# Gate and out projections as seven quarter products, and the down projection's weight sums made by GpSimd at each use

**Profile.** How to read it: one execution, slowest core, us unless ns; L and a number is a source line. 1 busy time by engine, 2 the same in 40 slices (tenths; PEclk the granted TensorE clock), 3 DMA queues, 4 the chain that set the end, 5 groups by cost and what they waited for, 6 DMA issues and landing times.

```text
span 3861.4 us, 43649 instructions; the slowest of 8 cores (3844.7 to 3861.4 us)
## 1 busy us (share of the span) xinstructions
PE 3801.3 (98%) x16704; PEld 3155.5 (82%) x16704; DVE 1345.5 (35%) x1846; ACT 532.1 (14%) x901; POOL 190.5 (5%) x165
## 2 busy tenths in 40 slices
PE   7999999999999999999999999999999999999999
PEld 5888788888888888888885688887788877888888
DVE  5323454333442334432342322442224312342222
ACT  1101121021210212100110100120011200111001
POOL 1344410000000000000000000000000000000000
PEclk9999999999999999999999999999999999999999
DMA  6655543533335333343463234445334533334332
GB/s 203 224 221 216 222 181 136 191 131 136 151 131 190 131 139 153 126 160 139 177 176 109 71 153 158 164 152 197 131 126 169 205 138 126 147 145 174 152 152 115
DMA packets 85546, 609.77 MB, mean 158 GB/s; under 512 B 8160, under 2 KB 13408, under 8 KB 48480
## 3 DMA queue, kind: packets, MB, share of 16 engines
q1 hardware_dynamic: 71488, 530.88, 37.6%
q0 software_dynamic: 4608, 58.72, 3.6%
q10 hardware_dynamic: 9248, 17.39, 1.3%
HBM read 520.98 MB, written 85.98 MB: 157 GB/s over the span
## 4 chain that ended last, share of the span: by engine, by line
PE 92%; issue 2%; DMA 2%; DVE 1%; POOL 1%; POOLq 1%; DVEq 0%; ACT 0%; ACTq 0%; SPq 0%
PE ps L484 77%; PE ps L446 5%; PE ps L466 5%; PE ps L437 2%; DVE pool L747 1%; DMA pool<-wz_r 1%; PE ps L458 1%; DMA pool<-w1s 1%; DMA pool<-w2s 0%; PE ps L521 0%; PE ps L533 0%; POOL pool L409 0%; POOLq L408 0%; POOL pool L406 0%; POOLq L405 0%
## 5 line engine op out<-in xcount | busy, mean ns | idle before, releaser
L484 PE MATMUL ps<-pool 128*128 128x256 f32 (+2 forms) x14336 | 3166.4, 382 | 18.2 <-POOL pool L409 13.7
L484 PEld LDWEIGHTS ps<-pool 128*128 128x128 f32 x14336 | 2712.3, 189 | 472.5 <-issue 34.9
L747 DVE TENSOR_TENSOR pool<-ps,pool 128x512 f32<-128x512 f32 (+2 forms) x924 | 655.5, 709 | 2234.6 <-PE ps L484 2074.2
L747 DVE TENSOR_TENSOR pool<-pool 128x528 f32<-128x528 f32 (+2 forms) x692 | 519.4, 751 | 155.7 <-ACT pool L578 98.5
L578 ACT ACTIVATE pool<-pool,smalls_s 128x256 f32<-128x256 f32 (+5 forms) x448 | 243.3, 543 | 532.5 <-DVE pool L747 510.4
L446 PE MATMUL ps<-pool 128*128 128x264 f32 (+2 forms) x1024 | 227.8, 382 | 10.5 <-DMA pool<-wz_r 10.5
L446 PEld LDWEIGHTS ps<-pool 128*128 128x128 f32 x1024 | 195.6, 191 | 39.6 <-issue 11.5
L466 PE MATMUL ps<-pool 128*128 128x512 f32 x512 | 222.9, 592 | 0.3 <-DVE pool L747 0.3
L578 ACT ACTIVATE pool<-ps 128x512 f32<-128x512 f32 (+4 forms) x104 | 59.4, 571 | 1137.9 <-PE ps L484 923.1
L466 PEld LDWEIGHTS ps<-pool 128*128 128x128 f32 x512 | 97.1, 190 | 115.5 <-issue 114.4
L578 ACT ACTIVATE pool<-ps,smalls_s 128x256 f32<-128x256 f32 (+5 forms) x160 | 83.1, 520 | 706.3 <-PE ps L484 402.0
(11 more groups left out here) (35 smaller groups left out, 289.9 us busy)
## 6 DMA issues: line engine op xcount, KB each, us to landing
pool<-w_sc SPq DMA_DIRECT2D x224, 1792.0 KB, 11.1
w_sc<-pool POOLq DMA_DIRECT2D x32, 1792.0 KB, 7.6
pool<-w1s SPq DMA_DIRECT2D x16, 1024.0 KB, 8.2
pool<-w2s SPq DMA_DIRECT2D x16, 1024.0 KB, 8.1
pool<-wz_r SPq DMA_DIRECT2D x32, 512.0 KB, 8.2
pool<-ow_r SPq DMA_DIRECT2D x32, 512.0 KB, 5.3
pool<-gate_sc ACTq DMA_DIRECT2D x16, 512.0 KB, 8.5
pool<-x_sc SPq DMA_DIRECT2D x4, 2048.0 KB, 10.2
```

Of the source, the lines that this page charges most:

```text
L484: mm = e.matmul(PS[:, BANK[p] + i, :n], pv(O_W + (2 * (s % 2) + i) * WS + which + k * 128, 128), moving(off_b, off_t, operand, k, n), star ...
L747: return e.tensor_tensor(out=out, in0=a, in1=b, op=op)
```

**Starting point.**

- median of 3 runs: 3867.52 us
- the profiled execution: 3863.18 us
- its span (slowest core): 3861.4 us
- PE busy: 3801.3 us (98%)
- DVE busy: 1345.5 us (35%)
- ACT busy: 532.1 us (14%)
- POOL busy: 190.5 us (5%), all in the first group
- PE's share of the chain of waits: 92%
- weights of a down block, `pool<-w2s`, 1024 KB: 8.1 us to landing
- whole blocks, `pool<-w_sc`, 1792 KB: 11.1 us to landing

**Computes.**

```python
x = x + 0.5 * ffn(layernorm(x))        # 1024 -> 4096 -> 1024, exact gelu
x = x + attn(layernorm(x))
x = x + 0.5 * ffn(layernorm(x))

def attn(T):                           # T: [4, 4096, 1024]
    Tn = T / sqrt(mean(T * T) + EPS) * norm_scale
    x, z = split(Tn @ in_w.T + in_b)   # in_w: [2048, 1024]
    gate = sigmoid(z)                  # the gate projection is 1024 x 1024
    xc = pointwise(depthwise_conv3(x))
    y = (ssm_f(xc) + ssm_b(xc)) * gate # 64 states each way, one scan over the sequence
    return T + y @ out_w.T + out_b     # the out projection is 1024 x 1024
```

**Change tried.** The gate projection (z) and the out projection (ow) are done as the feed-forward products are: two pairs of output tiles per group, each with seven quarter products, their weights in blocks through the pair buffers, their sums made and stored by GpSimd at first use and loaded whole afterwards. VectorE makes the operand differences for them. The gates are collected in the buffer of the hidden layer and stored from there; the out projection's results are added to x in place, with the bias added first by ScalarE. Groups of the second pass are taken in another order, so that the first of them needs gates of the second and third group only. For the down projection GpSimd makes the sums at every use (the list MADE), and only the 1024 KB of the weights themselves are loaded; nothing of it is stored.

```diff
-GROUPS = [(0, 530), (530, 1058), (1058, 1586), (1586, 2114), (1536, 2048), (1024, 1536), (512, 1024), (0, 512)]
+GROUPS = [(0, 530), (530, 1058), (1058, 1586), (1586, 2114), (1024, 1536), (1536, 2048), (512, 1024), (0, 512)]
...
-def between_passes():
-    g, q = NP - 1, NP
...
+def z_in(q, t):
+
+    return q - 1 if 0 < q < NP - 1 and t == 7 else None
+
+
+def ow_in(q, t):
+
+    return q + 1 if NP < q < NQ - 1 and t == 7 else None
+
+
+def pairs():
+
+    for q in range(NQ):
+        for t in range(16):
+            yield ("up" if t % 4 < 2 else "down", q, t)
+            for i in range(2):
+                if z_in(q, t) is not None:
+                    yield ("z", z_in(q, t), i)
+                if ow_in(q, t) is not None:
+                    yield ("ow", ow_in(q, t), i)
+        if q == NP - 1:
+            for kind, g in (("z", q - 1), ("z", q), ("ow", NP), ("ow", NP + 1)):
+                yield from [(kind, g, 0), (kind, g, 1)]
+
+
...
+FIRST = [s for s, pair in enumerate(PAIRS) if first_use(*pair)]
+
+MADE = [s for s, pair in enumerate(PAIRS) if s in FIRST or pair[0] == "down"]
...
                 for p in range(2):
                     n = 2 * (s % 2) + p
-                    if q == 0:
-                        if s >= 2:
-                            e.wait_ge(w_out[n], 16 * (s // 2))
-                        e.dma_start(out=pv(O_W + n * WS, 2048), in_=src[c, 2 * (t % 2) + p]).then_inc(w_in[n], 16)
+                    if s - 2 in FIRST:
+                        e.wait_ge(w_out[n], 16 * sum(1 for f in FIRST if f <= s - 2 and f % 2 == s % 2))
+                    if s in MADE:
+                        at = 2 * (i % 2) + p
+                        src = {"z": ap_wz, "ow": ap_ow}[kind][at] if kind in ("z", "ow") else \
+                            (ap_w1 if kind == "up" else ap_w2)[i // 4, at]
+                        e.dma_start(out=pv(O_W + n * WS, 2048), in_=src).then_inc(w_in[n], 16)
                     else:
-                        if s < 18:
-                            e.wait_ge(w_out[n], 16 * 8)
-                        e.dma_start(out=pv(O_W + n * WS, WS), in_=ap_wsc[t, p]).then_inc(w_in[n], 16)
+                        e.dma_start(out=pv(O_W + n * WS, WS), in_=ap_wsc[number, p]).then_inc(w_in[n], 16)
 
...
-            for n in range(32):
-                a = lambda which: pv(O_W + (n % 4) * WS + which, 512)
-                e.wait_ge(w_in[n % 4], 16 * (n // 4 + 1))
-                e.tensor_tensor(out=a(S1), in0=a(A21), in1=a(A22), op=ALU.add)
-                e.drain()
-                e.tensor_tensor(out=a(S2), in0=a(S1), in1=a(A11), op=ALU.subtract)
-                e.tensor_tensor(out=a(S3), in0=a(A11), in1=a(A21), op=ALU.subtract)
-                e.drain()
-                e.tensor_tensor(out=a(S4), in0=a(A12), in1=a(S2), op=ALU.subtract).then_inc(combined, 1)
-                e.wait_ge(combined, n + 1)
-                e.dma_start(out=ap_wsc[n // 2, n % 2], in_=pv(O_W + (n % 4) * WS, WS)).then_inc(w_out[n % 4], 16)
+            for f, s in enumerate(MADE):
+                kind, q, i = PAIRS[s]
+                number = {"up": i, "down": i, "z": 16 + i, "ow": 18 + i}[kind]
+                for p in range(2):
+                    n = 2 * (s % 2) + p
+                    a = lambda which: pv(O_W + n * WS + which, 512)
+                    e.wait_ge(w_in[n], 16 * (s // 2 + 1))
+                    e.tensor_tensor(out=a(S1), in0=a(A21), in1=a(A22), op=ALU.add)
+                    e.drain()
+                    e.tensor_tensor(out=a(S2), in0=a(S1), in1=a(A11), op=ALU.subtract)
+                    e.tensor_tensor(out=a(S3), in0=a(A11), in1=a(A21), op=ALU.subtract)
+                    e.drain()
+                    e.tensor_tensor(out=a(S4), in0=a(A12), in1=a(S2), op=ALU.subtract).then_inc(combined, 1)
+                    if s not in FIRST:
+                        continue
+                    e.wait_ge(combined, 2 * f + p + 1)
+                    e.dma_start(out=ap_wsc[number, p], in_=pv(O_W + n * WS, WS)).then_inc(w_out[n], 16)
 
 
...
-            def z_tile(g, m):
-                w, b, n = side(), aux_bank["z", g, m], zhalf(g)
-                e.wait_ge(tn_ok, DC * (g + 1))
-                for h in range(2):
-                    for k in range(DC):
-                        mm = e.matmul(PS[:, b + h, :n], pv(w + k * 128, 128), tn(g, k, h * n, n),
-                                      start=k == 0, stop=k == DC - 1)
-                mm.then_inc(aux_mm, 1)
 
...
-            def ow_tile(q, m):
-                w, b, n = side(), aux_bank["ow", q, m], 2 * half(q)
-                e.wait_ge(yg, max(yg_count[q, j] for j in range(4)))
-                for k in range(DC):
-                    mm = e.matmul(PS[:, b, :n], pv(w + k * 128, 128), pv(yg_place(q) + k * 512, n),
-                                  start=k == 0, stop=k == DC - 1)
-                mm.then_inc(aux_mm, 1)
-
...
+            def seven(kind, q, i, between=()):
+
+                s, n = PAIR_NO[kind, q, i], zhalf(q) if kind == "z" else half(q)
+                e.wait_ge(w_in[2 * (s % 2)], 16 * (s // 2 + 1))
+                e.wait_ge(w_in[2 * (s % 2) + 1], 16 * (s // 2 + 1))
+                for j, p in enumerate(ORDER):
+                    operand_there(p, kind, q, i)
+                    if p == 6 and s in MADE:
+                        e.wait_ge(combined, 2 * MADE.index(s) + 2)
+                    banks_free(p, s, kind, q, i)
+                    product(p, s, kind, q, n)
+                    for at, what in between:
+                        if at == j + 1:
+                            aux(what)
 
...
+            def store_gates(g, i):
+                a, n = GROUPS[g][0], zhalf(g)
+                e.wait_ge(gate_ok, 8 * (2 * g + i) + 8)
+                for m in (2 * i, 4 + 2 * i):
+                    e.dma_start(out=ap_gsc[m:m + 2, :, a:a + 2 * n].rearrange("m p t -> p m t"),
+                                in_=blocks(O_H, GW, m, 2, 0, 2 * n)).then_inc(gate_out[i], 16)
+
+            def z_pair(g, i):
+                copied("z", g, i)
+                through("z", g, i, ("11", "22", "12", "21"))
+                store_gates(g, i)
+
...
+            def combine(b, t, which, done):
+
+                for j in which:
+                    x, y = {0: (b(0, 1), b(0, 0)), 1: (b(1, 1), t(0)), 2: (b(1, 1), b(0, 1)), 3: (b(1, 0), t(1))}[j]
+                    tt(t(j), x, y, ALU.subtract).then_inc(done, 1)
...
+            def combine_tn(g, which):
+                n, (off, stride) = zhalf(g), zt_place(g)
+                combine(lambda k, h: blocks(tn_place(g), GW + 2, 4 * k, 4, 2 + h * n, n),
+                        lambda j: blocks(off, stride, 4 * j, 4, 0, n), which, zt_ok)
+
+            def combine_yg(q, which):
+                combine(lambda k, h: blocks(yg_place(q), 512, 4 * k, 4, h * 256, 256),
+                        lambda j: blocks(O_HT, HW, 4 * j, 4, 0, 256), which, yt_ok)
 
...
-            def attended(q, m):
-                if m == 0:
-                    e.wait_ge(x_in[q % 2], 16 * (q // 2 + 1))
-                aux_done(e, "ow", q, m)
-                stt(xk(q, m), PS[:, aux_bank["ow", q, m], :2 * half(q)], sc(SOUTB + m), xk(q, m),
-                    ALU.add, ALU.add).then_inc(x3_ok, 1)
+            def quarter(kind, q, i, step):
+
+                u, n, f = index(kind, q, i), zhalf(q) if kind == "z" else half(q), 2 * (i % 2)
+                h12, h21, h22 = tiles(O_H, f, 2, 1, n), tiles(O_H, 4 + f, 2, 0, n), tiles(O_H, 4 + f, 2, 1, n)
+                if step == 1:
+                    e.wait_ge(cp_of[kind], u + 1)
+                e.wait_ge(mm_of[kind], 7 * u + {1: 2, 2: 3, 3: 5, 4: 6, 5: 7}[step])
+                to, b, x = {1: (h12, 2, h21), 2: (h22, 4, h21), 3: (h22, 2, h22), 4: (h12, 4, h12), 5: (h21, 2, h21)}[step]
+                tt(to, pair(b, n), x, ALU.add).then_inc(ev_of[kind], 1)
+
+            def added(kind, q, i, step):
+
+                u, n, f = index(kind, q, i), half(q), 2 * (i % 2)
+                x = O_XB[q % 2]
+                x11, x12 = tiles(x, f, 2, 0, n), tiles(x, f, 2, 1, n)
+                x21, x22 = tiles(x, 4 + f, 2, 0, n), tiles(x, 4 + f, 2, 1, n)
+                if step == 1:
+                    e.wait_ge(*((doubled, DC * (q + 1)) if kind == "down" else (biased, DC * (q - NP + 1))))
+                e.wait_ge(mm_of[kind], 7 * u + step)
+                b = {1: 0, 2: 2, 3: 4, 4: 0, 5: 2, 6: 4, 7: 2}[step]
+                for to in {1: (x21, x22, x12), 2: (x12,), 3: (x22,), 4: (x11,), 5: (x22,), 6: (x12,), 7: (x21,)}[step]:
+                    tt(to, pair(b, n), to, ALU.add).then_inc(ev_of[kind], 1)
 
...
                 if q == NP - 1:
...
+                    seven("z", q - 1, 0, [(5, ("mean", LN2_LAST)), (7, ("msq", LN2_LAST))])
+                    seven("z", q - 1, 1)
+                    aux(("v", q))
+                    seven("z", q, 0)
+                    seven("z", q, 1)
+                    for m in range(4):
+                        aux(("wout", NP, m))
```

(194 more changed lines are left out.)

419 lines of the change are left out of this document (183 added, 236 removed).

**Forecast.** The prediction took TensorE, busy for 98% of the span, to bound the kernel. Its terms summed as 3867.5 - 62 (matmuls) - 9 (gate weights) - 8 (GpSimd wait) + 12 (entrances and slips) = 3800 us, range 3783 to 3822.

**After the run.** The edit saved 0.73% of the run time.

The changed kernel takes 3838.9 us (its undisturbed runs: 3836.0 to 3841.0 us), against 3867.5 us before: 0.9927 of it, 95% interval 0.9916 to 0.9939. That is 28.6 us less where 67 were forecast, and outside the range of 3783 to 3822 us. In some executions one die of the chip ran at a lower granted clock; all times here are of the others. The span of the slowest core went from 3861.4 to 3839.5 us.

The account below looks back on a forecast made before the run.

Parts of the forecast that it names:

- TensorE bounds the kernel, and its matmul work falls by 62 us: Gate and out projections as seven quarter products: 896 matmul instructions each, removing 33 + 29 = 62 us on TensorE's path.
- The wait for the gate weights goes, 9 us: TensorE's 10.5 us wait for gate weights should mostly go, as they come through the double-buffered pairs: -9 us.
- The first group's wait for GpSimd shrinks by 8 us: First group's 13.7 us wait for GpSimd: the down pairs lose the software store that delays each block's second sum, -8 us.
- Entrances of the new products and slips, 12 us: Operand differences and gate multiplications: some 0.7 us on four entrances, 4 us between the passes, +7; 5 more for slips.
- GpSimd's sums are ready in time and cost nothing: Sums for 56 more down pairs take about 21 us, ready before first use; VectorE's slower additions were given nothing.
- the strongest way to a slower kernel: VectorE's doubled addition time delays bank releases and operand differences in 56 later down pairs, 2 us or more each: about 3915 us.
- come through the double-buffered pairs: Gate weights now arrive through the double-buffered pairs, so most of the 10.5 us wait for them should go.
- The 28.6 us from a load's issue to the first use of its sums: Down pairs: first product needing the sums starts one pair and one product after the load's issue, 128 instructions or 28.6 us.
- the allowance for slips: An addition of 5 us for slips, beside the +7 us for the new entrances and the stretch between passes.

**Why the prediction was wrong.**

The forecast was 3800 us, and the kernel took 3838.9. **The main cause is a wait in SyncE's program that held back a weight load.** Behind the gate projection SyncE stores x, waits until it has landed, loads the next group's x, and only then comes to the load of the pair after next. The new gate projection put its own stores (530 KB each, twice what they were) beside these stores of x, with a pair's load of 3.7 MB in front; x took 32 us to land where it had taken 14.5, SyncE stood for up to 40 us, and TensorE ran out of weights for 20.3 us in the second group and 16.0 in the third. With only the stores of x issued one pair earlier the kernel took 3800.9 us, 38 us less, and TensorE's wait for these weights fell from 36.3 to 3.2 us. With only the wait moved behind the load, it took 3820.7 and 3823.1 us: about half of the loss is the blocked order, and half the transfers that meet there.

Point by point:

- *TensorE bounds the kernel, and its matmul work falls by 62 us.* Right in kind, too large in size. The matmul lines fell by 64.9 us (3617.1 to 3552.2), but TensorE's whole busy time by 48.8 (3801.3 to 3752.5). Two reasons. Busy time of single lines overlaps where TensorE changes from one to the other, and the plain tiles stood one by one between the pairs: in the kernel before a tile runs from 719.05 to 726.36 us while the next pair starts at 726.20. All TensorE lines and forms add up to 26 us over the engine's busy time before, and to 17 after, so 9 of the 65 us never were time. The rest is in other lines of TensorE, which took some 6 us more: the folded conv 3.2 (89.4 against 86.2 us, part of it at the lower clock behind its own wait) and the folding at the start 2.6 (45.8 against 43.2). The lower clock behind the two stalls for weights cost 4 us more, inside the 3552.2: with the stores of x issued earlier the same products took 3548.1 us.
- *The wait for the gate weights goes, 9 us.* It went (10.5 us), but a wait of 9.2 us for the third tap of the folded conv (pool<-vt_sc) took its place in the stretch between the passes of the slowest core (3.1 to 6.8 us in the others). The term was worth 1 us.
- *The first group's wait for GpSimd shrinks by 8 us, as the down pairs lose their store.* Right: 13.7 to 2.2 us. With the down projection's sums made once and stored, it was 14.7 us.
- *Entrances of the new products and slips, 12 us.* Too much. TensorE's waits for VectorE (without the 9.6 us of the folding at the start) rose only from 9.9 to 13.2 us, 3 us.
- *GpSimd's sums are ready in time and cost nothing.* Right, and they gain: with the stores of x issued earlier, making the down projection's sums at each use took 3800.9 us, storing and loading them 3818.9 us. 14.5 of these 18 us are the first group's waits for GpSimd. Next to GpSimd VectorE's additions from SBUF slowed from 709 to 858 ns in the mean, and TensorE's waits for VectorE didn't change. So the strongest way to a slower kernel, as the forecast had it, didn't come about.
- *The step that failed* is the one that wasn't written as a term: the weights "come through the double-buffered pairs", so their loads were taken to be in time, at no cost. They cost 36.3 us of waits, 20.3 and 16.0 us in two places. The 28.6 us from a load's issue to the first use of its sums was counted as if every load were issued when its buffer falls free. SyncE's timeline had said before the change that this stood close: in the kernel before, the stores, the wait and the reload at this point ended at 750.3 us, and the next pair's load went out at 751.4, just when its buffer fell free. There, the plain tiles between the pairs stretched each pair's time to 32 us; as two pairs of their own they no longer did.

The whole, in the slowest core: -48.8 (busy) + 36.3 (w_sc) + 9.2 - 10.5 (vt_sc for wz_r) - 11.5 (GpSimd) + 3.3 (VectorE) = -22.0 us, and the span went from 3861.4 to 3839.5. (The medians of the runs differ by more, 28.6 us: the profiled execution of the kernel before was a quick one, 3863.2 against 3867.5 us.) That the kernel with the stores of x issued earlier lands at 3800.9 us, near the forecast, is partly luck: TensorE's busy time was 3746.0 us there, 55 us less than before and not 62, and the allowance for slips was too high.

The trace agrees with two things that the Trainium skill states. "DMA: Bandwidth & Descriptors", in "Anatomy of one DMA — SWDGE (gpsimd) path", has any semaphore wait happen on the issuing sequencer before dispatch: here 40 us in which SyncE issues nothing. The same page, in "Issuing engines are not separate DMA queues", says that DMAs of ScalarE and SyncE interleave on the same 16 engines: the gate stores are ScalarE's, the stores of x SyncE's, and the latter slowed from 14.5 to 32 us.

What slowed the stores of x can be read from the packets of the changed kernel. First they stood behind the pair's load: issued from 753.2 us on, none of their packets had moved by 771 us (of the 180 packets under 8 KB from 753 to 771 us, 164 are ScalarE's and the other 16 are under 512 B). Then they ran beside the stores of the gates, and each packet took about twice its time (the rows stand under the first heading on the hardware below). What stays open is whether the gate stores alone were the reason, and why the kernel with stored sums and the old order waited only 22.6 us for its weights where the changed kernel waited 36.3.

**What to carry to other kernels.**

Where a change puts new work between the loads of a stream, write down the program order of the issuing engine around it, with every wait that it makes for something else (a store landed, a reload), and ask of each load when it is issued, not when its buffer falls free. A store whose landing is waited for belongs as early as its data allows, ahead of the burst and not in it. And take what TensorE saves from the engine's whole busy time or from the spacing of its starts: where short tiles alternate with other lines, busy times of lines count the overlaps twice.

**What the runs showed of the hardware that had not been expected.**

**The stores of x and of the gates were slow where they ran together.** The windows of the changed kernel, core 1 (the last three columns: TensorE's granted clock, DMA share, GB/s), with only these stores under way and with only weight loads:

```profile
780.00:785.00 5.00, 5.00 (x24) 4.22 (x24) 0.00 (x0) 0.00 (x0) 0.00 (x0) 1.00 1.07 184
...
815.00:820.00 5.00, 0.00 (x0) 0.00 (x0) 0.00 (x0) 0.00 (x0) 0.00 (x0) 0.50 1.06 341
```

All 16 engines are busy in both, at 184 and 341 GB/s. The short rows of the stores (2120 B) are not the reason, as the same packets are quick elsewhere. Packets, MB and share of the 16 engines' time by queue (q1 is SyncE's, q10 ScalarE's), first from 780 to 795 us of the changed kernel, then of the stores of x alone in the kernel before (735 to 748 us), then of the kernel with the stores of x issued earlier (780 to 795 us), where q10 stores the gates while q1 loads:

```profile
q1 hardware_dynamic: 869, 1.63, 64.9%
q10 hardware_dynamic: 473, 0.94, 42.4%
```

```profile
q1 hardware_dynamic: 848, 1.60, 36.0%
```

```profile
q1 hardware_dynamic: 962, 2.86, 71.6%
q10 hardware_dynamic: 631, 1.27, 31.2%
```

Share times 16 engines times the window, divided by the packets, is the time of one: 179 ns for x and 215 ns for the gates where both are stored, 88 ns for x alone, 119 ns for the gates beside loads. That one stream of stores slows the other is read from these rows; no run moved the gate stores alone. It isn't the whole reason either: in the kernel with stored sums (core 1) both ran together from 795 to 803 us at 110 and 122 ns, and at 213 and 226 ns only from 803 to 811.

**A stall costs more than its length.** TensorE's granted clock in the stall was 0.50 (1.2 GHz), and in the first 12 us after the matmuls came back its mean was 0.81, so part of them ran at 1.2 GHz and part at 2.4:

```profile
823.00:835.00 12.00, 12.00 (x44) 9.89 (x45) 0.71 (x1) 0.61 (x1) 8.97 (x8) 0.81 0.30 124
835.00:850.00 15.00, 15.00 (x70) 12.70 (x69) 5.81 (x9) 3.02 (x6) 1.01 (x1) 1.00 0.00 0
```

The first three pairs after it took 77.3 us, against 75.0 for three elsewhere: 2.3 us on top of the 20.3. The line of the folded conv, with its 9.2 us wait, took 89.4 us in all against 86.2 in the kernel before, which had no such wait.

**GpSimd slows too, and a source in PSUM escapes.** That VectorE's additions from SBUF double in time beside GpSimd was expected; the rest wasn't. Of VectorE's operations those with PSUM as a source kept their 708 ns beside GpSimd; those with both inputs in SBUF went to 1.45 us each, and GpSimd's own from 1.26 to 1.73 us at such times. Timelines of the kernel with the stores of x issued earlier, core 1, first VectorE and then GpSimd:

```profile
1587.31 0.71 DVE L825 TENSOR_TENSOR pool<-ps,pool 128x528 f32<-128x528 f32 x1 [2.85 <-PE ps L516]
1588.12 5.82 DVE L825 TENSOR_TENSOR pool<-pool 128x528 f32<-128x528 f32 x4
```

```profile
1587.02 1.26 POOL L447 TENSOR_TENSOR pool<-pool 128x512 f32<-128x512 f32 x1
...
1589.94 1.73 POOL L450 TENSOR_TENSOR pool<-pool 128x512 f32<-128x512 f32 x1
```

The Trainium skill's page "SBUF — State Buffer", in "Who interferes with whom", states that a VectorE instruction with two SBUF inputs contends with a GpSimd instruction that reads SBUF. These rows agree.

**GpSimd pays for a software store after issuing it.** A block that GpSimd starts right behind the store of the block before (issued at 745.42 us) has 4.6 us of idle time ahead of its second sum, where the program has a drain; one with no store just before it has 0.2:

```profile
751.86 1.27 POOL L447 TENSOR_TENSOR pool<-pool 128x512 f32<-128x512 f32 x1 [4.57 <-issue]
...
826.85 1.26 POOL L447 TENSOR_TENSOR pool<-pool 128x512 f32<-128x512 f32 x1 [0.24 <-issue]
```

Making a pair's sums without storing them takes 10.6 us (3061.89 to 3072.5 us), and 18.1 us with the stores (737.70 to 755.76 us). This fits the first group's waits for GpSimd, which went when the down pairs lost their stores and came back with them.
